# Token part of a vision tower: gates split on token rows, bias products moved, root's table loaded early, closed sum for one-token spans

**Profiler page.** The page is one execution under the profiler, slowest core; times in us unless marked ns, Lnnn a source line. Parts: engine busy times, 40 slices in busy tenths (PEclk is TensorE's granted clock), DMA queues, the critical chain, the costliest instruction groups (busy, mean ns, idle before and its releaser), DMA issues. The chain is left out here.

```text
span 6316.5 us, 274104 instructions
## 1 busy us (share of the span) xinstructions
PE 5535.8 (88%) x119222; PEld 4126.9 (65%) x119222; DVE 2848.9 (45%) x4430; ACT 2686.5 (43%) x5007; POOL 1105.3 (17%) x1049
## 2 busy tenths in 40 slices
PE   5999999999899899899999999999987687888888
PEld 4876788687768776777678677767874334343343
DVE  2443344344434443444344334434442666656573
ACT  2334433533353335333433443353334646455553
POOL 3220322032212222221222022203220000000000
PEclk9999999999999999999999999999998898888887
DMA  2111111111201110111111111111110000000000
GB/s 33 14 14 15 19 14 14 17 17 14 24 9 15 24 14 10 24 14 14 20 14 14 14 19 14 14 15 16 14 14 8 17 1 8 1 8 1 4 1 4
DMA packets 443121, 85.57 MB, mean 14 GB/s; under 512 B 437624, under 2 KB 437896, under 8 KB 441832
## 3 DMA queue, kind: packets, MB, share of 16 engines
q1 hardware_dynamic: 441960, 67.78, 8.6%
HBM read 63.52 MB, written 4.23 MB: 11 GB/s over the span
## 5 line engine op out<-in xcount | busy, mean ns | idle before, releaser
L217 POOL COPY x_T<-x_X 128x512 f32<-128x512 f32 x1024 | 1076.1, 1104 | 3606.6 <-ACTq L791 3436.5
L786 ACT ACTIVATE x_X<-ga 128x512 f32<-128x512 f32 x1280 | 751.8, 598 | 1092.8 <-PE ga L458 910.2
L642 DVE COPY x_X<-ev 128x512 f32<-128x512 f32 x640 | 438.5, 688 | 851.0 <-PE ev L477 805.5
L458 PEld LDWEIGHTS ga<-pw_rhs,x_X 64*64 64x64 f32 x32768 | 595.5, 135 | 283.1 <-issue 282.2
L642 DVE COPY V<-ev 104x512 f32<-104x512 f32 x608 | 411.3, 690 | 603.5 <-PE ev L424 451.5
L489 PEld LDWEIGHTS ev<-dft_consts,x_T 128*64 128x64 f32 x16384 | 577.4, 137 | 42.2 <-issue 41.9
L489 PE MATMUL ev<-dft_consts,x_T 128*64 128x80 f32 x16384 | 598.8, 234 | 4.8 <-POOL x_T L217 4.3
L458 PE MATMUL ga<-pw_rhs,x_X 64*64 64x64 f32 x32768 | 588.0, 218 | 7.8 <-issue 7.2
L450 PE MATMUL ga<-V,inv_w 40*64 40x512 f32 x4096 | 549.8, 604 | 31.4 <-ACT V L754 27.9
L642 DVE COPY Y<-ev 128x400 f32<-128x400 f32 (+1 forms) x768 | 463.0, 603 | 209.7 <-PE ev L489 165.5
L642 DVE COPY D<-ev 128x512 f32<-128x512 f32 x576 | 362.1, 684 | 336.8 <-PE ev L396 334.5
(11 more groups left out here) (200 smaller groups left out, 8306.9 us busy)
## 6 DMA issues: line engine op xcount, KB each, us to landing
mix_w<-in_sw SPq DMA_DIRECT2D x128, 400.0 KB, 8.0
coords<-in_coords SPq DMA_DIRECT2D x66, 96.0 KB, 2.1
maps<-Y SPq DMA_DIRECT2D x128, 16.0 KB
raw<-maps SPq DMA_DIRECT2D x8, 256.0 KB, 3.4
out<-out_t SPq DMA_DIRECT2D x8, 256.0 KB, 3.3
w<-in_w SPq DMA_DIRECT2D x3, 512.0 KB, 6.8
fc_rhs<-in_fc_w SPq DMA_DIRECT2D x32, 0.4 KB
dft_consts<-in_dft SPq DMA_DIRECT2D x1, 336.0 KB
```

The lines of the kernel that those rows point to most:

```text
L217: pool.tensor_copy(x_T[:, :, H * bc + h0:H * bc + h0 + 16].rearrange("p c (s n) -> p c s n", n=2), blocks.rearrange("p (s a n c) -> p a c ...
L458: last = pe.matmul(ps[HALF * bp:HALF * bp + HALF, HALF * s:HALF * s + HALF], x_X[r:r + HALF, g, col:col + HALF], pw_rhs[r:r + HALF, :], st ...
L642: dve.tensor_copy(dst, src).then_inc(ev_taken, 1)
L786: x_new = act.activation(blocks.rearrange("p (s a n) -> p s a n", s=8, a=2)[:, :, bc, :], ga[n % N_GA][:, :].rearrange("p (s n) -> p s n", ...
```

**Timings so far.**

| | us |
|---|---|
| median of 3 runs | 6297.6 (6286.88 to 6300.43) |
| profiled execution: own time | 6318.31 |
| profiled execution: span | 6316.5 |
| PE busy in the span | 5535.8 (88%) |
| DVE busy | 2848.9 (45%) |
| ACT busy | 2686.5 (43%) |

**Reference program.**

```python
h = h + _L0_attn_ref(_layernorm(h), ...)   # windows of 32 tokens, selective scan
h = h + _L0_ffn_ref(_layernorm(h), ...)    # 16 experts, the best 2 of each token

def step(h, inp):                  # the scan, from h = 0 in each window
    d_t, b_t, c_t, u_t = inp
    dA = jnp.exp(d_t[..., None] * A)
    h = dA * h + (d_t * u_t)[..., None] * b_t[:, None, :]
    y = jnp.einsum('bdn,bn->bd', h, c_t)

topk_vals, topk_idx = jax.lax.top_k(gate_logits, 2)
topk_w = softmax(topk_vals)
h = relu(einsum('bsh,ehf->bsef', x, w1) + b1)
expert_out = einsum('bsef,efh->bseh', h, w2) + b2
moe = sum of the two chosen experts, weighted; then layernorm(x + moe)
```

**Patch.** Four things. The gates are split in their bf16 parts with tokens on the partitions (`gate_p`), and the parts are turned by bf16 products with an identity; VectorE then makes one copy of them, and ScalarE copies the turned f32 gates for the bias products. The bias products and the second expert's first product are issued ahead of the wait for the parts. A square root of one column is issued at a block's start, after the scans and after the experts, which has ScalarE load that table there. In the tail, where the state starts at zero and no step follows, y is delta u times the sum over n of B_n C_n, so the loop over 16 states is replaced by that sum: a product, a reduction, a spread by TensorE and a multiplication.

```diff
+        bc_t, bc_sum = sb("bc_t", [P, 2, DS]), sb("bc_sum", [P, 2])
+        gate_p = sb("gate_p", [P, NT, 3, 2 * NE], BF16)
+        gate_r = sb("gate_r", [P, NT, 2 * NE])
+        ident16 = sb("ident16", [P, P], BF16)
...
@@ -1204,10 +1210,15 @@
                 for j, (c, n) in enumerate(rows):
                     last = pe.matmul(psB[0:n, HB + DS * j:HB + DS * j + DS], u[:, c:c + n], xproj[:, DTR:DTR + DS],
                                      start=True, stop=True)
+                if win == 1:
+                    for j, (c, n) in enumerate(rows):
+                        last = pe.matmul(psB[0:n, HB + BC + DS * j:HB + BC + DS * j + DS], u[:, c:c + n],
+                                         xproj[:, DTR + DS:DTR + 2 * DS], start=True, stop=True)
                 last.then_inc(S_(b_turned), 1)
                 wait(pos_ready, len(cuts))
-                wait(parts_ready)
-                for k in range(len(cuts)):
+                if win > 1:
+                    wait(parts_ready)
+                for k in range(len(cuts) if win > 1 else 0):
                     wait(delta_ready)
                     stand_alone(pe)
                     m = len(rows) // len(cuts)
@@ -1215,11 +1226,18 @@
                         c, n = rows[j]
                         last = pe.transpose(psA[0:n, P * j:P * j + P], du[:, c:c + n], ident[:, :])
                     last.then_inc(S_(du_turned), 1)
-                wait(b_copied)
-                wait(du_copied, len(cuts))
+                if win > 1:
+                    wait(b_copied)
+                    wait(du_copied, len(cuts))
+                else:
+                    pe.wait_ge(S_(bc_summed), 1)
+                    for hf in range(2):
+                        last = pe.matmul(psA[:, hw * hf:hw * hf + hw], bc_sum[0:tp, hf:hf + 1].to_broadcast([tp, DI]),
+                                         ident[0:tp, 0:tp], start=True, stop=True)
+                    last.then_inc(S_(bc_spread), 1)
                 ws = min(HB, w)
                 slots = [psA[:, HB:2 * HB], psB[:, 0:HB], psB[:, HB:2 * HB]]
-                for s in range(scans(w)):
+                for s in range(scans(w) if win > 1 else 0):
 
                     def spread_c(n, i):
                         for hf in range(2):
@@ -1313,9 +1331,21 @@
                     last = pe.transpose(psB[0:2 * NE, P * j:P * j + tp],
                                         gate[0:tp, 2 * j:2 * j + 2, :].rearrange("p a e -> p (a e)"), ident[0:tp, 0:tp])
                 last.then_inc(S_(gateT_ready), 1)
+                wait(gate_split)
+                for j in range(nt):
+                    last = pe.matmul(psB[0:96, HB + P * j:HB + P * j + tp],
+                                     gate_p[0:tp, j, :, :].rearrange("p s a -> p (s a)"), ident16[0:tp, 0:tp],
+                                     start=True, stop=True)
+                last.then_inc(S_(splitT_ready), 1)
+                wait(relu_ready, 1)
+                stand_alone(pe)
+                first(*steps[1])
+                wait(gate_copied)
+                for c, n in cuts:
+                    packed(psA, b2, gate_t, c, n)
                 wait(parts_ready)
                 for i, (e, c, n) in enumerate(steps):
-                    if i:
+                    if i >= 2:
 
                         wait(relu_ready, i)
                         stand_alone(pe)
@@ -1324,10 +1354,7 @@
 
                         wait(gated, i - 1)
                     gates(i, e, c, n)
-                    if i == 0:
-                        for c, n in cuts:
-                            packed(psA, b2, gate_t, c, n)
-                    else:
+                    if i:
                         second(i - 1, *steps[i - 1])
                 second(i, *steps[i])
                 layernorm(res, hr_ready)
@@ -1347,6 +1374,10 @@
                 nt, tp = max(hw // P, 1), min(hw, P)
 
                 cuts = cut(hw)
+
+                def sqrt_table():
+
+                    act.activation(std_first[:, :], eps[:, :], ACT.Sqrt)
 
                 def layernorm():
                     for c, n in cuts:
@@ -1360,6 +1391,7 @@
                     for c, n in cuts:
                         act.activation(cen[:, c:c + n], psA[:, c:c + n], ACT.Copy).then_inc(S_(cen_ready), 1)
 
+                sqrt_table()
                 layernorm()
                 layernorm()
                 wait(z_ready)
@@ -1381,15 +1413,16 @@
                 act.activation(both(delta, w), both(delta, w), ACT.Exp, scale=-1.0).then_inc(S_(exp_ready), 1)
                 wait(exp_ready)
                 act.activation(both(delta, w), both(delta, w), ACT.Ln, bias=1.0).then_inc(S_(ln_ready), 1)
-                for k in range(len(cuts)):
+                for k in range(len(cuts) if win > 1 else 0):
                     wait(du_turned)
                     j = slice(m // len(cuts) * k, m // len(cuts) * (k + 1))
                     act.activation(du_t[0:tp, j, :], psA[0:tp, P * j.start:P * j.stop].rearrange("p (j d) -> p j d", d=DI),
                                    ACT.Copy).then_inc(S_(du_copied), 1)
-                wait(b_copied)
-                wait(du_copied, len(cuts))
-                stand_alone(act)
-                for i in range(DS * scans(w)):
+                if win > 1:
+                    wait(b_copied)
+                    wait(du_copied, len(cuts))
+                    stand_alone(act)
+                for i in range(DS * scans(w) if win > 1 else 0):
                     s, n = i // DS, i % DS
                     if i >= 2:
 
@@ -1421,6 +1455,10 @@
                                        psA[:, HB:2 * HB].rearrange("p (h n) -> p h n", h=2)[:, :, 0:n], ACT.Relu,
                                        bias=b1[:, e:e + 1]).then_inc(S_(relu_ready), 1)
                         i += 1
+                        if i == 1:
+                            wait(gateT_ready)
+                            act.activation(gate_t[:, 0:hw], psB[0:2 * NE, 0:hw], ACT.Copy).then_inc(S_(gate_copied), 1)
+                sqrt_table()
                 layernorm()
 
             blocks(act, body)
@@ -1432,6 +1470,7 @@
             for q in range(3):
                 r = slice(32 * q, 32 * q + 32)
                 dve.tensor_copy(sel[r, :, :], ident[r, r].rearrange("p (n a) -> p n a", a=1).to_broadcast([32, 32, P]))
+            dve.tensor_copy(ident16[:, :], ident[:, :])
             dve.wait_ge(S_(xdt_turned), 1)
             dve.tensor_copy(xdt_t[:, :], psA[0:DTR, 0:DI]).then_inc(S_(xdt_ready), 1)
             dve.wait_ge(S_(draw_w_made), 1)
@@ -1536,7 +1575,15 @@
                     dve.tensor_scalar(both(du, w, c, n), paired(psA, c, n), dt_b[:, :], 0.0, ALU.add, ALU.max)\
                         .then_inc(S_(pos_ready), 1)
                 wait(xbc_ready)
-                split(psB[0:2 * DS, 0:hw])
+                if win > 1:
+                    split(psB[0:2 * DS, 0:hw])
+                else:
+                    wait(b_copied)
+                    link(dve.tensor_tensor(bc_t[0:tp, :, :], b_t[0:tp, 0:2, :],
+                                           psB[0:tp, HB + BC:HB + BC + 2 * DS].rearrange("p (j n) -> p j n", n=DS),
+                                           ALU.mult))
+                    dve.tensor_reduce(bc_sum[0:tp, :], bc_t[0:tp, :, :], mybir.AxisListType.X, ALU.add)\
+                        .then_inc(S_(bc_summed), 1)
                 wait(ln_ready)
                 wait(pos_ready, len(cuts))
                 marks = []
@@ -1549,6 +1596,13 @@
                 wait(delta_ready, len(cuts))
                 slots = [(psA, HB), (psB, 0), (psB, HB)]
                 for s in range(scans(w)):
+                    if win == 1:
+                        dve.wait_ge(S_(bc_spread), 1)
+                        link(dve.tensor_tensor(flat(hc[0], w), both(du, w), flat(psA, w), ALU.mult))
+                        link(dve.scalar_tensor_tensor(out=both(yz, w), in0=both(u, w), scalar=Dp[:, :],
+                                                      in1=flat(hc[0], w), op0=ALU.mult, op1=ALU.add))
+                        dve.tensor_tensor(both(yz, w), both(yz, w), both(sz, w), ALU.mult).then_inc(S_(yz_ready), 1)
+                        continue
                     for n in range(DS):
                         i = DS * s + n
                         wait(bc_ready, 2 * i + 1)
@@ -1621,9 +1675,15 @@
                     link(dve.tensor_tensor(g[a, 0:m, :], g[a, 0:m, :],
                                            gw[a, 1 + k, 0:m].rearrange("p (n a) -> p n a", a=1).to_broadcast(at), ALU.mult))
                 dve.tensor_tensor(gate[a, 0:m, :], gate[a, 0:m, :], gate2[a, 0:m, :], ALU.add).then_inc(S_(gate_ready), 1)
-                wait(gateT_ready)
-                link(dve.tensor_copy(gate_t[:, 0:hw], psB[0:2 * NE, 0:hw]))
-                split(gate_t[:, 0:hw])
+                wait(gate_ready)
+                gate_v = gate[a, 0:m, :].rearrange("p (j h) e -> p j (h e)", h=2)
```

(15 more changed lines are left out.)

**Outcome.** The kernel now needs 1.2% less time.

The kernel takes 6218.47 us (median of 4 runs, 6212.07 to 6225.57) against 6298.16 before (median of 4 runs, one more than in the table above). The medians differ by 79.7 us; the ratio is 0.988, 95% interval 0.9861 to 0.990, which is 63 to 88 us. Forecast were 50 us, and 6,234 to 6,262 as the range.

The account below looks back on a forecast made before the run. The prediction took the token part's serial chain of waits, four blocks and a tail, to bound the end. Gates and root's table gave 4 x 6.4, plus 24 for the tail: 50 us saved, so 6,248 us, range 6,234 to 6,262.

Parts of the forecast that it names:

- TensorE's 88% busy share: Whole kernel: the forecast said this share belongs to the earlier convolution part, which is not touched.
- Gates: Each block's gates: TensorE works on without a long wait, loop in step at 13.0 us, not 17.2; saves 4.2 us.
- a little more if the clock rises earlier: Gates: allowance on top of the 4.2 us a block, given no size.
- Root's table: Layernorm after the scans and block's last: 1.28 us load leaves the chain, some 1.1 us each, 2.2 a block.
- Tail: After the blocks: closed sum, two table loads and a shorter gate stretch gain about 24 us.
- The way in which it would have ended slower: Expert loop: TensorE's clock stays lower, 128 steps of 4.9 us instead of 2.6, near 6,540 us; chance of slower 0.02.

**Why the forecast had the direction and missed the size.**

The main cause of the missed size is TensorE's clock, and it is shown: 50 us were forecast from the removed waits, the new order and the closed sum, with each product at its old duration; of the other 30, some 28 (3.8 a block at the gates and 3.2 at the layernorms, see the first two points below) are products that now run faster. The change takes away stretches in which TensorE stood still or nearly so, and the products behind them now run at the granted clock of 1.00 instead of 0.50. With products added to the kernel before that only fill those waits, and nothing of the change, the time fell from 6318.22 to 6280.16 us (ratio 0.993, 0.9902 to 0.9958), and the stages concerned lost 7.6 us a block, 30 us in four blocks. The forecast of 50 us missed the measured 79.7 by 30.

The forecast also put TensorE's 88% busy share down to the convolution part. In the token part of the kernel before it was busy 81% of the time (1136.65 of 1399.10 us), at a granted clock of 0.85 on average (0.89 after), and it held the largest part of the chain that ended last (14% of the whole span, VectorE 5%). So the time that its products take reaches the end.

- **Gates: 4.2 us a block forecast, 8.0 measured.** The forecast had TensorE go from the turn of the gates straight on to the bias products and the second expert's first product, where it had waited for VectorE's split. The order came out as foreseen: the split hides behind the turn, and the copy of the parts behind the products. The step that failed was to price the moved products by their durations before: 2.01 us for the second expert's first product, 3.71 for the bias products, 1.03 and 1.9 for spread and second product. These were durations at 0.50, behind a wait of 5.5 us. In the new order they took 1.42, 1.91, about 0.55 and 1.08, so the expert loop was in step 9.17 us after the turn began and not at the forecast 13.0 (17.18 before). With only this part of the change in the kernel it was 9.24. The forecast allowed "a little more if the clock rises earlier"; it was nearly as much again.
- **Root's table: 2.2 us a block forecast, 5.4 measured** (3.37 + 2.03 at the two layernorms). The forecast was that ScalarE's load of the square root's table leaves the chain, 1.1 us each. The waits alone gave 0.88 us each, 1.8 together, as TensorE still had variance products to finish, so that term was nearly right. The failing step was to end the sum at the wait. Behind the load the spread of the third layernorm (the products that bring the reciprocal deviation to all channels) fell from 2.76 to 1.97 us, and the centring product of the fourth from 3.72 to 1.98, at clocks of 0.62 and 0.51 before and 1.00 after. With the load left in place and one product that nobody reads in the wait, the spread took 1.97 as well, so the longer products come from TensorE's rest and not from the load. The Trainium skill, "TensorE: Matmul & The Clock Gate", section "HAM oscillation — how this bites in real kernels", describes waits that let the clock fall, so that the next stretch of matmuls starts at the lower rate; the traces here agree in kind, with 0.62 and 0.51 behind waits of 0.82 and 1.57 us, which are shorter than the waits shown there.
- **The load itself.** It took 1.28 us in every trace, began 0.02 us behind the last square, and the square root began 0.02 us after its end. The Trainium skill, "ScalarE: Activation LUTs", section "What ACT_TABLE_LOAD costs", gives the same 1283 ns for the load and adds a drain of some 1380 ns; the load agrees, and no such drain appears in these rows.
- **Tail: 24 us forecast, 23.3 measured**, of which the closed sum alone, put into the kernel before, gave 21.3 (trace) and 9 to 35 (times). The tail ran at the lower clock before and after (0.51 and 0.52), so the durations read there held, and the sum over rows came out within a microsecond.
- **A load left out:** root's table was also loaded in the first layernorm of every block. In the first block this load stood on the chain; that block's first two layernorms lost 2.3 us, and the block 16.6, three more than the others. In the other three blocks the layernorm ran at 0.50 and its variance products ended 1.27 us after the load (third block: 5583.86 and 5582.59), so the load was hidden there, and taking it away gave nothing: 9.2 us before and after.
- **The way in which it would have ended slower**, an expert loop at the lower clock, did not come: the loop's products take 1.06 us, as before.

Sum of the traces: blocks 16.6 + 13.5 + 13.6 + 13.7 and tail 23.3, 80.7 us, beside 79.7 by the medians.

What stays open: the parts, each put alone into the kernel before, gained more than the whole (34 to 67 us for the square roots issued early, 28 to 61 for the gates' part, 9 to 35 for the tail's closed sum). The traces put much of the excess at a block's start, where the first layernorm runs at 0.50 in the whole (9.2 us in the last three blocks, in two traces) and partly at 1.00 in the parts (5.7 to 7.7 us in most blocks with the early square roots or the gates' part alone). Where the clock has risen there, the load of root's table counts too: with the gates' part alone it stood on the chain of that layernorm in the third block (7.7 us), and with the early roots it is gone (5.8 at best). Why the clock is granted there in one program or block and not in another was not found.

**What to carry to other kernels.**

Before pricing a product that moves, read the granted clock of the stretch in which its duration was measured: behind a wait it may be a duration at half the clock, and what removes the wait can give back both, as it did here. Sum such a change twice, at the old durations and at those that the same product shows where the clock is full, and let the range reach from one to the other. If a wait must stay, products in it that nobody reads can pay for themselves, as they did here by 0.4 to 1.0% of the whole time.

**What the runs showed of the hardware that was not expected.**

- A wait of only 0.82 us for a table load, with 1.57 us more before the next product, went together with a fall of the clock from 1.00 to 0.51, which lasted until 8.5 us after the load's end; one product of 0.89 us that nobody reads, put into the first wait, kept the clock at 1.00.
- Behind 5.5 us of rest TensorE then worked for 9.5 us at 0.50 before the clock rose; where it went on without that rest, the clock was at 1.00 about 4 us after the turn's start.
- The clock at a block's start differed between blocks of one execution of one program: the same layernorm took 5.7, 7.2 and 9.2 us.
- The same table load stood on the chain in one block and cost nothing in the others: in the first block the variance products took 1.91 us (granted clock 0.75 over the layernorm's first 6.4 us) and the load ended after them; in the third they took 3.41 us at 0.50 and outlasted it by 1.27 us.
